# A two-layer graph transformer on 8 cores: idle products on a blank tile, rows spread in another order, and a new order of calls

**Profile.** How to read it: one execution, slowest core, us unless ns; L and a number is a source line. 1 busy time by engine, 2 the same in 40 slices (tenths; PEclk the granted TensorE clock), 3 DMA queues, 4 the chain that set the end, 5 groups by cost and what they waited for, 6 DMA issues and landing times.

```text
span 171.8 us, 5196 instructions; the slowest of 8 cores (170.4 to 171.8 us)
## 1 busy us (share of the span) xinstructions
PE 157.9 (92%) x1924; PEld 145.1 (84%) x1924; DVE 137.5 (80%) x540; ACT 132.5 (77%) x435; POOL 86.6 (50%) x93
## 2 busy tenths in 40 slices
PE   6999869999798999999999999999999899999940
PEld 6999859699597999999998999999999767788720
DVE  1679999998999996879854898860998199796994
ACT  3277999999899899659998593567979979995410
POOL 1724849698576238262444224960185042995032
PEclk9999999999999999999999999999999999999995
DMA  5999720000000000000000000000000000001222
GB/s 151 257 288 329 186 82 4 0 0 4 2 6 0 0 6 0 0 4 2 0 4 0 4 0 2 4 0 0 6 0 4 0 6 0 4 2 34 63 77 77
DMA packets 5689, 6.90 MB, mean 40 GB/s; under 512 B 544, under 2 KB 4896, under 8 KB 5664
## 3 DMA queue, kind: packets, MB, share of 16 engines
q1 hardware_dynamic: 5248, 6.29, 12.7%
q10 hardware_dynamic: 416, 0.28, 0.5%
HBM read 5.52 MB, written 1.05 MB: 38 GB/s over the span
## 4 chain that ended last, share of the span: by engine, by line
PE 62%; DVE 21%; ACT 9%; issue 5%; POOL 2%; POOLq 0%; ACTq 0%; DVEq 0%
PE bank L598 12%; PE bank L618 12%; PE bank L474 7%; PE bank L646 6%; DVE probs L1284 5%; PE bank L539 5%; PE bank L503 3%; PE bank L523 3%; PE bank L493 3%; PE bank L432 3%; ACT probs L950 3%; PE bank L568 2%; PE bank L655 2%; DVE raw_mlp L1343 2%; PE bank L449 2%
## 5 line engine op out<-in xcount | busy, mean ns | idle before, releaser
L308 POOL TENSOR_TENSOR probs<-probs,shares 128x512 f32<-128x512 f32 x32 | 33.8, 1072 | 45.7 <-DVE shares L1293 45.4
L950 ACT ACTIVATE probs<-probs,least 128x128 f32<-128x128 f32 x128 | 49.8, 401 | 0.7 <-DVE least L1284 0.5
L950 ACT ACTIVATION_READ_ACCUMULATOR probs<-probs,least 128x1 f32 x128 | 25.6, 200 | 0.0
L979 ACT ACTIVATE hid<-bank,cols 128x256 f32<-128x256 f32 x32 | 13.5, 476 | 9.4 <-PE bank L598 9.1
L618 PE MATMUL bank<-w_hi,hid_hi 128*128 128x256 f32 x64 | 18.4, 288 | 0.1
L963 ACT ACTIVATE probsT<-bank 128x512 f32<-128x512 f32 x32 | 17.3, 607 | 1.1 <-PE bank L539 1.1
L618 PE MATMUL bank<-w_lo,hid_hi 128*128 128x256 f32 x64 | 17.9, 279 | 0.0
L618 PE MATMUL bank<-w_hi,hid_lo 128*128 128x256 f32 x64 | 17.9, 279 | 0.0
L985 ACT ACTIVATE raw_mlp<-bank 128x256 f32<-128x256 f32 x32 | 11.8, 383 | 6.8 <-PE bank L646 6.0
L539 PE MATMUL bank<-ident,probs 128*128 128x128 f32 x128 | 17.0, 275 | 0.1
L1323 DVE CAST hid_hi<-hid 128x512 fp32r<-128x512 f32 x16 | 7.1, 445 | 10.5 <-PE bank L618 5.5
(11 more groups left out here) (136 smaller groups left out, 481.4 us busy)
## 6 DMA issues: line engine op xcount, KB each, us to landing
raw_mlp<-w SPq DMA_DIRECT2D x2, 1024.0 KB, 11.8
acts<-x_in SPq DMA_DIRECT2D x4, 256.0 KB, 7.3
out<-acts SPq DMA_DIRECT2D x8, 128.0 KB, 1.8
adj_sb<-adj_in SPq DMA_DIRECT2D x4, 128.0 KB, 7.9
wq_raw<-wq ACTq DMA_DIRECT2D x1, 256.0 KB, 3.9
wk_raw<-wk SPq DMA_DIRECT2D x1, 256.0 KB, 6.4
wv_raw<-wv SPq DMA_DIRECT2D x1, 256.0 KB, 7.1
wo_raw<-wo SPq DMA_DIRECT2D x1, 256.0 KB, 8.0
```

Source lines behind the costliest of these rows:

```text
L308: nc.gpsimd.tensor_tensor(part, part, shares[n % 2][:, r, :, :].unsqueeze(3) .broadcast_to([128, PAIR, KH, N]), ALU.mult).then_inc(normali ...
L950: last = nc.scalar.activation(probs[n % 2][:, j, h, :], probs[n % 2][:, j, h, :], ACT.Exp, scale=-1.0, bias=least[n % 2][:, j, h:h + 1], a ...
L979: last = nc.scalar.activation(hid[d % 2][:, i, :], up_bank[:, i * PN:(i + 1) * PN], ACT.Gelu, bias=col("b1", m))
```

**Starting point.**

| what | before |
|---|---|
| time, median of 3 runs | 173.28 us (173.07 to 173.81) |
| the profiled execution's own time | 173.56 us |
| its span, slowest core | 171.8 us |
| spans of the 8 cores | 170.4 to 171.8 us |
| mean granted TensorE clock of the cores | 0.986 to 0.994 |
| TensorE (PE) busy | 157.9 us, 92% |
| VectorE (DVE) busy | 137.5 us, 80% |
| ScalarE (ACT) busy | 132.5 us, 77% |
| GpSimd (POOL) busy | 86.6 us, 50% |

**Task.**

```python
# layer 0
nx = _ln(x, ln1_g, ln1_b)
q, k, v = nx @ wq + bq, nx @ wk + bk, nx @ wv + bv          # 8 heads of 32
bias = jnp.where(adj_matrix > 0, 0.1 * edge_attr_matrix * adjf, -jnp.inf)
attn = softmax(q @ k.T / sqrt(32) + bias)
x1 = x + (attn @ v @ wo + bo)
x  = x1 + gelu(_ln(x1, ln2_g, ln2_b) @ w1 + b1) @ w2 + b2
# layer 1
q, k, v = x @ Wq.T + bq, x @ Wk.T + bk, x @ Wv.T + bv
pros = softmax(where(adj == 0, -16384.0, q @ k.T))
z = v
for _ in range(4):
    z = 0.9 * pros @ z + 0.1 * v
y = _layernorm(x + z) * gamma + beta
```

**Patch.**

- A tile `blank` is set to zero by VectorE as its first instruction; the idle products read it instead of the identity, and TensorE's list starts as soon as it is there. GpSimd's constants are waited for by the first spreading product.
- The list of rows has a new order, so that the gain and the shift of the first norm fall into two banks. They are spread first, one row each; the first norm starts after the first of them and waits for the second before its second step. The other rows are spread between the first transpose and the first scores, the last of them (`spread_rows(4)`) before the scores, where it stood after them.
- `copy_rows` waits and counts accordingly, and ScalarE copies the third bank first.
- The lists of calls of TensorE, ScalarE, VectorE and GpSimd are in a new order throughout. The calls themselves, and their number, are the same, but for `spread_rows(0)` and `spread_rows(1)`, whose four rows are spread by four calls.

```diff
-ROWS = ["ln1_g", "ln1_b", "bv", "bo", "ln2_g", "ln2_b", "b2", "hop_bv", "gamma", "beta"]
+ROWS = ["ln1_g", "gamma", "ln1_b", "beta", "bv", "bo", "ln2_g", "ln2_b", "b2", "hop_bv"]
...
+        blank = sb("blank", [128, 128])
...
@@ GpSimd's list
             far_edges(0)
-            hop_mask(0)
             edge_bias(0)
             root(0, 1)
             root(0, 2)
-            residual(0)
-            residual(1)
...
@@ TensorE
-                    nc.tensor.matmul(idle_bank[:, 0:N], ident[:, :], ident[:, :], start=True, stop=True)
+                    nc.tensor.matmul(idle_bank[:, 0:N], blank[:, :], blank[:, :], start=True, stop=True)
...
-            def spread_rows(i):
-
-                if i == 0:
-                    pe.wait_ge(cols_loaded, 16)
-                for r in range(2):
-                    for k in range(KH):
-                        last = nc.tensor.matmul(row_bank[i][:, r * F + k * 128:r * F + (k + 1) * 128],
-                                                col(ROWS[2 * i + r], k).broadcast_to([128, 128]), ident[:, :],
-                                                start=True, stop=True)
-                last.then_inc(rows_spread, 1)
+            def spread_row(r, done):
+
+                for k in range(KH):
+                    last = nc.tensor.matmul(row_bank[r // 2][:, r % 2 * F + k * 128:r % 2 * F + (k + 1) * 128],
+                                            col(ROWS[r], k).broadcast_to([128, 128]), ident[:, :],
+                                            start=True, stop=True)
+                last.then_inc(done, 1)
+
+            def spread_ln1(i):
+
+                if i == 0:
+                    pe.wait_ge(cols_loaded, 16)
+                    pe.wait_ge(consts_ready, 2)
+                spread_row(2 * i, ln1_rows_spread)
+
+            def spread_final(i):
+
+                if i == 0:
+                    pe.wait_ge(normed, 1)
+                spread_row(2 * i + 1, rows_spread)
+
+            def spread_rows(i):
+
+                spread_row(2 * i, rows_spread)
+                spread_row(2 * i + 1, rows_spread)
...
-            pe.wait_ge(consts_ready, 2)
+            pe.wait_ge(blank_ready, 1)
 
             keep_busy(6, att_bank)
-            spread_rows(0)
-            spread_rows(1)
+            keep_busy(2, up_bank)
+            spread_ln1(0)
+            spread_ln1(1)
+            keep_busy(4, att_bank)
+            transpose_input(0)
+            keep_busy(2, att_bank)
+            spread_final(0)
+            spread_final(1)
             spread_rows(2)
-            keep_busy(2, up_bank)
-            transpose_input(0)
-            keep_busy(4, att_bank)
             feature_major(0, 0)
             feature_major(0, 1)
-            keep_busy(2, att_bank)
             spread_rows(3)
+            spread_rows(4)
             scores(0, 0)
             scores(0, 1)
             scores(0, 2)
             scores(0, 3)
             transpose_input(1)
-            spread_rows(4)
+            values(0)
             feature_major(1, 0)
             feature_major(1, 1)
-            values(0)
             transpose_input(2)
...
@@ ScalarE
-                act.wait_ge(rows_spread, i + 1)
-                if i == 0:
-                    act.wait_ge(normed, 1)
+                act.wait_ge(rows_spread, 2 if i < 2 else 2 * i)
...
             split_high("wq")
-            copy_rows(0)
             input_high(0)
             split_high("wk")
+            copy_rows(2)
+            copy_rows(0)
             copy_rows(1)
-            copy_rows(2)
             copy_qk(0, 0)
+            split_high("wv")
             copy_qk(0, 1)
             copy_rows(3)
-            split_high("wv")
+            copy_rows(4)
             split_high("wo")
             input_high(1)
-            copy_rows(4)
             exponentials(0, 0)
...
             exponentials(2, 3)
-            exponentials(3, 0)
             gelu(0, 0)
...
             gelu(0, 3)
-            split_high("hwq")
-            split_high("hwk")
+            exponentials(3, 0)
             mlp_high(1)
...
@@ VectorE
+            nc.vector.memset(blank[:, :], 0.0).then_inc(blank_ready, 1)
...
                 if kind == 0 and p == 0:
-                    dve.wait_ge(rows_spread, 1)
+                    dve.wait_ge(ln1_rows_spread, 1)
                     gain = row_bank[0][:, 0:F]
...
                 if kind == 0 and p == 0:
-                    shift = row_bank[0][:, F:2 * F]
+                    dve.wait_ge(ln1_rows_spread, 2)
+                    shift = row_bank[1][:, 0:F]
...
             split_low("wq")
+            square_edges(0)
             input_low(0)
             scale_q_biases()
             split_low("wk")
-            square_edges(0)
             norm_stats(0, 1)
             norm_centre(0, 1)
+            split_low("wv")
             norm_apply(0, 1)
             norm_stats(0, 2)
             mask_round(0, 0)
             input_low(1)
             mask_round(0, 1)
+            norm_centre(0, 2)
+            invert_sums(0, 0)
+            norm_apply(0, 2)
+            square_edges(1)
+            invert_sums(0, 1)
+            square_edges(2)
             mask_round(0, 2)
-            split_low("wv")
...
```

More of the change, by code:

```diff
@@ L354, in _ @@
             far_edges(2)
+            edge_bias(2)
             normalise_round(0, 0)
@@ L358, in _ @@
             normalise_round(0, 3)
-            edge_bias(2)
             root(0, 3)
-            far_edges(3)
-            edge_bias(3)
             normalise_round(1, 0)
+            residual(0)
+            residual(1)
+            residual(2)
             normalise_round(1, 1)
@@ L366, in _ @@
             normalise_round(1, 3)
-            residual(2)
-            residual(3)
             root(1, 0)
+            far_edges(3)
+            edge_bias(3)
             normalise_round(2, 0)
             normalise_round(2, 1)
+            add_b2(0)
             normalise_round(2, 2)
             normalise_round(2, 3)
-            add_b2(0)
-            hop_mask(1)
+            residual(3)
             root(1, 1)
@@ L379, in _ @@
             hop_split_low("hwk")
+            hop_split_low("hwv")
             add_b2(1)
+            hop_mask(0)
+            hop_mask(1)
             root(1, 2)
-            hop_split_low("hwv")
             normalise_round(3, 1)
-            add_b2(2)
             normalise_round(3, 2)
             normalise_round(3, 3)
+            z_part(0)
             normalise_round(4, 0)
-            hop_mask(2)
+            hop_residual(0)
             normalise_round(4, 1)
@@ L392, in _ @@
             normalise_round(4, 3)
-            add_b2(3)
[L394 to L399, removed]
+            add_b2(2)
+            normalise_round(5, 0)
+            z_part(1)
+            normalise_round(5, 1)
+            hop_mask(2)
+            hop_residual(1)
+            add_b2(3)
+            hop_mask(3)
             normalise_round(5, 2)
             normalise_round(5, 3)
-            hop_mask(3)
             normalise_round(6, 0)
@@ L714, in _ @@
             weigh(1, 2)
+            mlp_transpose(0)
             weigh(1, 3)
@@ L720, in _ @@
             up(0, 0)
+            output(1)
             values(3)
-            output(1)
+            up(0, 1)
             transpose_probs(2, 0)
@@ L738, in _ @@
             weigh(2, 3)
+            down(0, 2)
+            down(0, 3)
+            up(1, 0)
             transpose_input(4)
-            up(1, 0)
             output(2)
@@ L787, in _ @@
             transpose_input(6)
+            transpose_probs(4, 3)
             up(3, 1)
-            forward(0, 0, 0)
             feature_major(6, 0)
             up(3, 2)
+            down(3, 0)
+            up(3, 3)
             feature_major(6, 1)
-            transpose_probs(4, 3)
-            up(3, 3)
-            down(3, 0)
+            down(3, 1)
             scores(6, 0)
@@ L799, in _ @@
             scores(6, 3)
-            down(3, 1)
+            forward(0, 0, 0)
+            down(3, 2)
             back(0, 0, 0)
-            down(3, 2)
             down(3, 3)
@@ L808, in _ @@
             transpose_probs(5, 1)
+            transpose_input(7)
+            back(0, 1, 0)
             back(0, 0, 1)
-            back(0, 1, 0)
-            transpose_input(7)
+            transpose_probs(5, 2)
+            forward(0, 2, 0)
             forward(0, 1, 1)
-            forward(0, 2, 0)
-            transpose_probs(5, 2)
-            transpose_probs(5, 3)
+            feature_major(7, 0)
             back(0, 2, 0)
             back(0, 1, 1)
-            feature_major(7, 0)
+            transpose_probs(5, 3)
             forward(0, 3, 0)
@@ L821, in _ @@
             feature_major(7, 1)
+            back(0, 3, 0)
             back(0, 2, 1)
-            back(0, 3, 0)
             scores(7, 0)
@@ L829, in _ @@
             forward(0, 3, 1)
+            values(7)
             back(1, 0, 0)
@@ L833, in _ @@
             forward(1, 0, 1)
+            back(1, 1, 0)
+            back(1, 0, 1)
+            forward(1, 2, 0)
```

(158 more changed lines are left out.)

157 lines of the change are left out of this document (71 added, 86 removed).

**Predicted.** It took a chain of single dependencies to bound the kernel before 18 us, ScalarE from 18 to 30 us, TensorE from about 50 us; 173.28 us less 1.5 (1.1 opening, 0.4 waits) gave 171.8 us, range 169.9 to 173.6 us.

**Effect.** The kernel needs nearly the same time, 0.33% less.

The kernel after takes 173.0 us (median of 20 runs, 172.86 to 173.29), the kernel before 173.68 us in as many runs beside it (173.07 to 173.85). The ratio is 0.9967 with a 95% interval of 0.9961 to 0.9973, so 0.57 us or 0.33% were won (the ratio compares the means of the runs, and so differs a little from that of the medians). The forecast was 0.9% and 171.8 us. Times and ratios are of runs in which the two dies (cores 0 to 3 and 4 to 7) kept level; two runs in which two cores of one die ran at a mean clock of 0.83, of 190.71 us (opening alone) and 189.77 us (waits filled), are left out.

A forecast was written before the change was run, and what follows sets the result against it.

The forecast's parts named there:

- the first norm 0.7 us earlier: Opening: with a bank per row the first norm needs two spreading products instead of four, about 0.7 us less.
- the first scores come 0.2 us earlier: Opening: rows moved between first transpose and first projection leave the first scores only some 0.2 us earlier.
- the first exponential comes 1.1 us earlier: End of opening: row copies and wv split done sooner, so ScalarE's first exponential at 16.9 us, about 1.1 us earlier.
- 0.4 us for waits closed in the middle and in the tail: Middle and last 11.80 us: the new order closes waits there, worth some 0.4 us.
- The strongest way to the other side: Sweep 3: exponentials behind MLP weight splits stall TensorE, giving back 2.5 us, 174.3 us; slower by over 0.5% had 0.15.

The follow-up runs named there:

- opening alone: The new opening up to the first exponentials, with the order of calls before in everything behind it, against the kernel before: 173.17 us, ratio 0.9982.
- waits filled: The kernel after with four idle products ahead of the scores of sweep 1 and three behind them: 172.9 us, ratio 0.9954 against the kernel before.

**Why the prediction missed.**

The direction was right, the size was not: 1.5 us were forecast from the median of 173.28 us, 0.57 us were measured, 0.33% with an interval of 0.27 to 0.39%. The main cause of what was won is the new order of calls behind the first exponentials: alone it gives a ratio of 0.9955 (0.8 us, interval 0.9943 to 0.9967), the opening alone 0.9982 (0.3 us, 0.9968 to 0.9995). The main cause of what was missed is that the first scores came 0.57 us later in the mean of the cores, where they were forecast 0.2 us earlier. Together the two parts give 0.9967, no more than the order alone. TensorE's clock, which now falls on part of the cores, takes a part of the rest; how much is not settled, as the intervals touch.

- **The forecast said that the blank tile and the two banks start the first norm 0.7 us earlier, and that the first scores come 0.2 us earlier.** The norm did start earlier, at 5.58 instead of 6.24 us in the mean of the eight cores. The scores did not, and this is the step that failed: they begin at 14.80 us where it was 14.23 us. The forecast counted the rows that move from before the norm to behind it, but not the last two rows, which stood behind the first scores and now stand ahead of them: eight more records, 0.9 us at 0.11 us each. An estimate: 0.9 us on top of a forecast of 0.2 us earlier gives 0.7 us later, and 0.57 us were measured. The forecast also read one core, the slowest of the profiled run, and took its opening for that of all. That core was one whose records became fast late; core 0 of the same run was 1.45 us ahead of it at the scores and ended 1.3 us ahead.

- **It said that the first exponential comes 1.1 us earlier and that this is won at the end.** This term of the sum, the larger one, was 0.29 us in the mean of the cores. The way from the scores to the exponentials did get shorter as forecast, by 0.85 us, since the last row copies and the split of wv are out of it; the 0.57 us lost ahead of the scores took most of that back. Between the slowest cores it reads as 16.73 instead of 17.98 us, but these are two different cores: the four of the kernel after whose clock stayed up begin at 17.34 to 17.43 us. The opening alone, with the order before in the rest, had the last norm 0.30 us earlier and the kernel 0.3 us faster; its four runs in which no core had a low mean clock took 173.05 to 173.17 us, its three others 173.60 to 173.86 us, where the kernel before took 173.64 us. So the earlier exponentials do arrive at the end, but as 0.3 us and not 1.1. What the opening also gives is a narrower spread: the spans of the cores over all runs scatter by 0.2 us (standard deviation) after, and by 0.5 us before.

- **It allowed 0.4 us for waits closed in the middle and in the tail.** That term was too small by half: the new order behind the opening won 0.8 us alone. Most of it shows between 40 and 60 us, where TensorE is busy for 19.39 instead of 18.47 us and no longer waits 0.5 us for a gelu and 0.4 us for a copy of k. From the scores of the last sweep to the end the cores take 34.9 us where they took 34.6 us, so the tail, from which the forecast hoped for a part, shows no gain. The order costs 0.64 us first: with it alone the scores of sweep 1 (the second pair of graphs) begin at 23.33 instead of 22.69 us, as VectorE makes the last masks later. Kept only up to 75 us, the new order was 0.44 us ahead at 74 us and had lost nearly all of it at 93 us; that kernel took 173.62 us, as before. So the gain was kept only where the new order went on to the end; whether its last part wins something of its own, or the seam between the two orders cost something, is open.

- **It did not think of the clock at all.** TensorE ran at 1.00 from 18 to 30 us before, and the forecast took its pace there as given. In the kernel after it waits 1.15 us and 0.65 us in close succession, and on four of eight cores the granted clock goes from 1.00 to 0.50 for 3.4 us. Those cores began their first scores 0.3 to 0.7 us ahead of the other four and have their last norm 0.2 us behind them (166.69 against 166.47 us in the mean). Over 20 runs, a core's mean clock is below 0.984 in 48 of 160 cases, where it was so in none of 152 before; these cores end at 171.09 us in the mean, the others at 170.84 us, and in 18 of the 20 runs the slowest core is one of these or level with one. With seven idle products in the two waits it is so in none of 32, the mean span goes from 170.9 to 170.6 us, and the ratio from 0.9967 to 0.9954 (0.9941 to 0.9967, which touches the 0.9961 to 0.9973 of the whole change). The mark of 0.984 is rough: a traced core that did fall, with the new order alone, had 0.984. The opening has a slow pace too: in the kernel before the same 24 records took 2.93 us on one core and 4.30 us on another, as the step from 0.22 to 0.11 us between records came between 4.5 and 7.5 us over its eight cores. The Trainium skill, TensorE: Matmul & The Clock Gate, section "What's actually happening", has the slow clock as the default that activity releases, decided by a monitor that runs on its own and is not reset when a kernel starts. By that rule the moment can differ from core to core, and the traces agree. The same section has it vary by 500 ns either way; the cores of this one run differ by 3 us, and the measurement decides.

- **The strongest way to the other side** was that ScalarE's later exponentials of sweep 3 starve TensorE. On the slowest cores they begin at 60.9 us instead of 48.9 us, and TensorE is full all the same (20.00 of 20.00 us between 70 and 90 us). It did not come.

What stays open: the two parts alone add up to 0.63%, the kernel with the filled waits reaches 0.46% (0.33 to 0.59%), and the intervals are too wide to say whether anything is lost in joining them. And why cores 4 to 7 fell and cores 0 to 3 did not, with waits of the same lengths, the traces don't say; with the new order alone, whose waits are nearly the same (0.94 and 0.66 us on its slowest core), one core of eight fell in the profiled run.

**What to carry to other kernels.**

Where the time is that of the slowest of several cores, read a stage on all of them before a gain is put on it; a gain that only the profiled core can have is worth the distance to the next one. A wait of TensorE costs more than its length when the clock falls behind it, so a new order should be read for where it bunches waits, and a few idle products in such a wait can be cheaper than the wait closed elsewhere (172.9 us with seven of them, 173.28 us with the masks moved forward instead). Idle products that end before the data they bridge to has come can make things worse: with six of them starting 0.53 us earlier and nothing else changed, some cores ended at 172 to 173.2 us, up to 3.3 us behind others of the same run, and the time rose from 173.64 to 174.09 us (ratio 1.0016, 0.9990 to 1.0042, so the loss in time is not clear).

**What the runs showed of the hardware.**

- Two waits of 1.15 and 0.65 us with 1.2 us of scores between them were followed by a fall of the granted clock to 0.50; so were one of 0.28 and one of 1.58 us. The fall lasted 3.4 us where it was traced and came on some cores only; others with waits of the same lengths stayed at 1.00.
- In the opening the records are 0.22 us apart and later 0.11 us, while the granted clock is shown as 1.00 from the start. The column has nothing of this first slow stretch; the distance of the records has.
- The slow stretch of the opening ended between about 3.8 us and about 10.4 us of the span over the cores and kernels seen, the latest on a core where TensorE had stood still for 0.72 us at 4 us.
